# Token gathers placed ahead of the scatters, a bfloat16 one-hot table, and the final sums moved into the experts' stage

## The chip, the core and the metric

The kernel runs on one core of one Trainium2 chip. The metric is device microseconds of one execution. The core has five engines that run their own instruction streams and meet at semaphores: PE (TensorE, matrix products; PEld is its loading of weights), DVE (VectorE), ACT (ScalarE), POOL (GpSimd) and SP (SyncE, which here only issues DMAs). ACT and POOL issue DMAs too; the indirect ones (gather and scatter by a list of rows) are POOL's.

## What is computed

A vision tower: patch tokens with layer norm, a recurrent cell over 38 steps, and one transformer block with attention and a mixture of experts. 32 images of 38 tokens are 1,216 tokens of 256 numbers. Only the last part matters here:

```python
def _moe(x, w_router, wg, wu, wd):
    xf = x.reshape(-1, E)
    probs = softmax(xf @ w_router)
    topw, topi = top_k(probs, 2)                 # 2 of 8 experts
    topw = topw / sum(topw)
    combine = sum(one_hot(topi, 8) * topw[..., None], axis=1)
    g = silu(einsum('td,xdh->txh', xf, wg))      # 256 -> 704
    u = einsum('td,xdh->txh', xf, wu)
    eo = einsum('txh,xhd->txd', g * u, wd)       # 704 -> 256
    return einsum('txd,tx->td', eo, combine)
y = h + _moe(_rmsnorm(h, g2), ...)
```

## The kernel before

The program is a row of stages, each a block of instruction streams with a barrier of all engines at its end: front, scan (the recurrent cell), cell output, rotary, attention, router, experts, combine. Tokens lie in 10 tiles of 128 rows (NT = 10, the last rows are padding); each has 2 picks of an expert, so there are 20 picks of 128 (PICKS).

**Router stage.** It starts the loads of all expert weights (SP, 17 MB), norms the tokens, finds the two experts of each, and sorts the picks by expert into 26 tiles of 128 slots (TILES), each tile belonging to one expert. For each slot a list, `of_slot`, holds the row of its token and the row for its result. The list comes from a product with one-hot rows: DVE compares the place of each pick with 0 to 127 (`rows`, L1345, four operations of five picks each), writes the slot's tile times the token's place and number (`value`, L1341 and L1342), and PE sums 20 products of `rows` and `value` in PSUM (L1219). DVE then copies the table (L1356) and works the list out in a chain of short operations that ends in the cast of L1363 (`places_ready`). Meanwhile ACT's queue has stored the normed tokens into `x_rows` in DRAM (L1241, ten stores, semaphore `x_out`). POOL waits for `places_ready` and for all of `x_out` and gathers the tokens of tiles 0 and 1 (L1372).

**Experts' stage.** For each of the 26 tiles: gather 128 tokens (POOL), transpose them (PE, L1421; ACT copies, L1480), gate and up products (PE, L1443, in two halves), silu (ACT, L1496), their product (DVE, L1512), transposes of this hidden value (PE, L1434; ACT copies), down products (PE, L1456), a copy out of PSUM into `y_tile` (DVE, L1518), and a scatter of the 128 results into `y_rows` in DRAM (POOL, L1410). PE is pipelined by hand. Turn c does, in this order: the transposes of the hidden value of tile c-1; the load of tile c's expert number into a register (`expert(c)`, L1425) and the gate and up products of tile c; the transposes of the tokens of tile c+1; the load of tile c-1's expert number and its down products. Turns 0 and 1 and the last three are written out, turns 2 to 23 are a loop. `x_tile` and `y_tile` have two buffers each, by the parity of the tile. Semaphores: `x_in` (one for each buffer) says that a gather has landed, `xt_done` counts the token transposes, `y_ready` the copies into `y_tile`, `y_out` (one for each buffer) the scatters that have landed. The DVE copy into a `y_tile` buffer waits for the scatter of two tiles ago. POOL's order is: gather of tile t+2 (after `xt_done` t+1: its buffer was just read), then the scatter of tile t (after `y_ready` t+1), and so on, at last a wait for all scatters.

**Combine stage.** SP loads the two result rows of each token, ten tiles (L1563); DVE adds them, weighted, to the residual in `h_all`, two operations for each tile (L1557); SP stores the sums to the output (L1566).

Of the kernel before, what the change touches and what calls it, by code (L numbers as in the profile page):

```python
# [9 lines left out]
BF16 = mybir.dt.bfloat16  # L10
ds = bass.ds

P = 128
# [3 lines left out]
E = 256  # L17
# [14 lines left out]
TOPK = 2  # L32
TILES = (TOKENS * TOPK + EXPERTS * (P - 1)) // P
# [1098 lines left out]
def router_stage(nc, d, ps, hh, const, c_in, wg, wu, wd, w_in, wd_in, w_hi, w_lo,  # L1132
# [7 lines left out]
    with Mem(nc, "router") as m:  # L1140
# [16 lines left out]
        hi, lo = slots[:, 0], slots[:, 1]  # L1157
        past, inside = m.sb("past_bound", [P, PICKS, TILES + 1]), m.sb("inside_tile", [P, PICKS, TILES])
        tile_of, in_tile = m.sb("tile_of", [P, PICKS]), m.sb("place_in_tile", [P, PICKS])
        rows = m.sb("row_of_pick", [P, PICKS, P])  # L1160
        value = m.sb("value_of_pick", [P, PICKS, 2, TILES])
        table = m.sb("slot_table", [P, 2, TILES])
        packed, empty, wrap = (m.sb(n, [P, TILES]) for n in ("slot_pick", "slot_empty", "slot_second"))
        places = m.sb("slot_places", [P, 2, TILES])
# [208 lines left out]
                            bounds_check=NT * P - 1, oob_is_err=False).then_inc(x_in[t % 2], 16)  # L1373


def experts_stage(nc, ps, wg, wu, wd, w_in, wd_in, tile_expert, of_slot, x, x_in, x_rows, y_rows, ident):


    HALF = HID // 2
    FULL = HID // P  # L1380
# [2 lines left out]
    with Mem(nc, "experts") as m:  # L1383
# [4 lines left out]
        (xt_done, xt_out, gu_done, g_ready, h_ready, ht_done, ht_out, y_done, y_ready) = (m.sem(n) for n in (  # L1388
            "xt_done", "xt_out", "gu_done", "g_ready", "h_ready", "ht_done", "ht_out", "y_done", "y_ready"))
        y_out = [m.sem(f"y_out{s}") for s in range(2)]  # L1390
        block = m.stack.enter_context(nc.Block())

        def cycles(eng, cycle):
# [6 lines left out]
            for c in range(TILES - 2, TILES + 1):  # L1400
                cycle(c, c % 2, False)

        @block.gpsimd
        def _(pool):
            for t in range(TILES):
                if t + 2 < TILES:
                    pool.wait_ge(xt_done, t + 1)
                    gather(pool, x, x_rows, of_slot, t + 2, x_in)
                pool.wait_ge(y_ready, t + 1)
                pool.indirect_dma_start(y_rows, bass.IndirectOffsetOnAxis(ap=of_slot[:, 1, t:t + 1], axis=0), y[:, t % 2], None,  # L1410
                                        bounds_check=PICKS * P - 1, oob_is_err=False).then_inc(y_out[t % 2], 16)
            for s in range(2):
                pool.wait_ge(y_out[s], 16 * (TILES // 2))

        @block.tensor
        def _(pe):
# [88 lines left out]
        def _(dve):  # L1505
# [30 lines left out]
                    cycle(2 * i + s, s, True)  # L1536
            for c in range(TILES - 2, TILES + 1):
                cycle(c, c % 2, False)


def combine_stage(nc, r, w_hi, w_lo, y_rows, out):

    with Mem(nc, "combine") as m:
        y = m.sb("y_picks", [P, NT, TOPK, E])
        added = [m.sem("added_hi"), m.sem("added_lo")]
        y_in = [m.sem(f"y_in{t}") for t in range(NT)]
        stored = m.sem("out_stored")
        block = m.stack.enter_context(nc.Block())

        @block.vector  # L1550
        def _(dve):
            for t in range(NT):
                dve.wait_ge(y_in[t], 16)
                for k, w in enumerate((w_hi, w_lo)):
                    if k:
                        dve.wait_ge(added[0], t + 1)
                    dve.scalar_tensor_tensor(out=r[:, t], in0=y[:, t, k], scalar=w[:, t:t + 1],  # L1557
                                             in1=r[:, t], op0=ALU.mult, op1=ALU.add).then_inc(added[k], 1)

        @block.sync  # L1560
        def _(sp):
            for t in range(NT):
                sp.dma_start(y[:, t], y_rows.rearrange("(k n q) e -> n q k e", k=TOPK, q=P)[t]).then_inc(y_in[t], 16)  # L1563
            for t in range(NT):
                sp.wait_ge(added[1], t + 1)
                sp.dma_start(out[t * P:(t + 1) * P], r[:, t]).then_inc(stored, 16)  # L1566
            sp.wait_ge(stored, 16 * NT)


def build(nc, d, out):  # L1570
# [4 lines left out]
    with nc.psum_tensor("ps", [P, 8, 512], F32) as ps, Mem(nc) as m:  # L1575
        ident = m.sb("ident", [P, P])
        h_all, xh_all = m.sb("h_all", [P, NT, E]), m.sb("xh_all", [P, NT, E])
        router_const = tuple((m.sb(name, shape), name) for name, shape in (
            ("w_router", [P, EC, EXPERTS]), ("g2_rows", [P, E]), ("rows_before", [P, P]), ("all_ones", [P, P]),
            ("valid_rows", [P, NT]), ("tile_starts", [P, TOKENS // P + 1]), ("tile_index", [P, TILES]), ("spare_slots", [P, 2, NT]),  # L1580
            ("row_places", [P, P]), ("tile_bounds", [P, TILES + 1]), ("pick_index", [P, PICKS]), ("own_place", [P, 1])))
        with Mem(nc) as rows:
            o_all = xh_all
            o_in = [rows.sem(f"o_in{i}") for i in range(NT)]
            out_weights, rotary_weights, attention_weights = (
                tuple((rows.sb(f"{name}_t", shape), name) for name, shape in group) for group in (
                    (("W_out", [P, EC, E]), ("g1", [P, EC])),
                    (("wq", [P, EC, E]), ("wk", [P, EC, E]), ("wq_perm", [P, EC, E]), ("wk_perm", [P, EC, E]),
                     ("cos", [P, T]), ("sin", [P, T])),
                    (("wv", [P, EC, E]), ("wo", [P, EC, E]), ("causal", [P, T]), ("head_mask", [P, HG]))))  # L1590
            out_in, rotary_in, attention_in = (rows.sem(n) for n in ("out_w_in", "rotary_w_in", "attention_w_in"))
            with nc.cleanup_on_exit(), Mem(nc) as cell:
                kbd = cell.sb("keys_by_group", [P, T, B8, B4, NH_CELL])
                qbd = cell.sb("queries_by_group", [P, T, B8, B4, NH_CELL])
                vrow = [cell.sb(f"v_row{s}", [VROWS, E], BF16) for s in range(2)]
                beta = [cell.sb(f"beta{s}", [P, B8 * E]) for s in range(2)]
                states = [cell.sb(f"state{a}", [P, B8 // 2 * E]) for a in range(2)]
                scan_const = tuple((cell.sb(name, shape, dt), name) for name, shape, dt in (
                    ("minus_part_rows", [VROWS, 2, P], BF16), ("same_head", [P, NH_CELL], F32)))
                row_in = [cell.sem("row_in0"), cell.sem("row_in1")]  # L1600
                beta_in = [cell.sem("beta_in0"), cell.sem("beta_in1")]
                zeroed, const_in = cell.sem("zeroed"), cell.sem("scan_const_in")
                front_stage(nc, d, ps, h_all, ident, [(t, name, const_in) for t, name in scan_const], kbd, qbd, v_rows,
                            beta_rows, vrow, beta, states, zeroed, row_in, beta_in)
                scan_stage(nc, d, ps, kbd, qbd, v_rows, beta_rows, o_all, vrow, beta, states, ident,
                           [t for t, _ in scan_const], const_in, row_in, beta_in, o_in,
                           [(t, name, arrived) for group, arrived in (
                               (out_weights, out_in), (rotary_weights, rotary_in), (attention_weights, attention_in))
                            for t, name in group])
            router_in, w_in, wd_in = (m.sem(n) for n in ("router_const_in", "gate_up_weights_in", "down_weights_in"))  # L1610
            xnT, qr, kr = (rows.sb(n, [P, EC, TOKENS]) for n in ("xnT", "q_rot", "k_rot"))
            cell_output_stage(nc, ps, o_all, o_in, h_all, xh_all, xnT, ident, *(t for t, _ in out_weights), out_in, y_rows)
            wq, wk, wq_perm, wk_perm, cos, sin = (t for t, _ in rotary_weights)
            rotary_stage(nc, ps, xnT, qr, kr, (wq, wk, wq_perm, wk_perm), cos, sin, rotary_in)
            attention_stage(nc, d, ps, xnT, qr, kr, *(t for t, _ in attention_weights), attention_in, h_all, xh_all, ident,
                            [(t, name, router_in) for t, name in router_const])
        w_hi, w_lo = m.sb("w_hi", [P, NT]), m.sb("w_lo", [P, NT])
        with Mem(nc) as experts:
            wg, wu = (experts.sb(n, [P, EXPERTS, EC, HID]) for n in ("expert_wg", "expert_wu"))
            wd = experts.sb("expert_wd", [P, EXPERTS, HID // P + 1, E])  # L1620
            tile_expert = experts.sb("tile_expert", [P, TILES], mybir.dt.int32)
            of_slot = experts.sb("token_and_pick_of_slot", [P, 2, TILES], mybir.dt.int32)
            x = experts.sb("x_tile", [P, 2, E])
            x_in = [experts.sem("x_in0"), experts.sem("x_in1")]
            router_stage(nc, d, ps, xh_all, [t for t, _ in router_const], router_in, wg, wu, wd, w_in, wd_in,
                         w_hi, w_lo, tile_expert, of_slot, x, x_in, x_rows, ident)
            experts_stage(nc, ps, wg, wu, wd, w_in, wd_in, tile_expert, of_slot, x, x_in, x_rows, y_rows, ident)
        combine_stage(nc, h_all, w_hi, w_lo, y_rows, out)


def host_layout(np, bf16, inp):
# [95 lines left out]
```

## Time and profile before

| | |
|---|---|
| three runs | 862.48, 862.60, 868.11 us, median 862.6 us |
| the profiled execution | 865.28 us; the profile's span in it 863.5 us |
| PE busy | 667.4 us, 77% of the span |
| DVE, ACT, POOL busy | 367.7, 291.3, 370.1 us |
| gate products, up products, down products | 71.6, 70.4, 79.0 us |
| one gather, one scatter on POOL | 1.04, 1.02 us |
| granted PE clock, mean | 0.896 of full speed (2.4 GHz) |

The busy times add up what an engine worked on, whether or not anything waited for it. A row of the timeline gives a start, a duration, the engine, the line, what is written from what, a count of merged instructions, and, in brackets, how long the engine stood idle before and which other work it then waited for; "issue" stands there where the profile shows nothing that it waited for. Matrix products overlap, and their ends are modelled, so starts are the safer numbers.

### The profile page before, as it was taken

The page shows a single profiled execution, that of the slowest core. Times are in us where ns is not written, and L with a number is a line of the kernel's source. Part 1 is how long each engine was busy: PE and PEld are TensorE (multiplying, and loading weights), DVE is VectorE, ACT ScalarE, POOL GpSimd, SP SyncE. Part 2 cuts the span into 40 slices and gives each one's busy share as a digit, 9 for nine tenths or more (in the row PEclk, how much of TensorE's full clock was granted, in tenths as well). Part 3 has the DMA queues.
Part 4 walks back from the last instruction along what each step waited for, and adds up shares of the span by engine and source line. Part 5 has one row for each costly group of instructions (what it writes and reads, how often), then busy time and mean ns, then how long its engine had stood idle before and what let it go on. Part 6 is the DMA issues. An engine that isn't in the chain of part 4 may idle for free. (4 is left out here: it accounts for less than half of the span.)

```text
span 863.5 us, 13381 instructions
## 1 busy us (share of the span) xinstructions
PE 667.4 (77%) x4620; PEld 421.1 (49%) x4621; DVE 367.7 (43%) x759; ACT 291.3 (34%) x603; POOL 370.1 (43%) x350
## 2 busy tenths in 40 slices
PE   5988668887887874596788884447999999999880
PEld 4655323333333333374577764434665665666550
DVE  2577746455555563534666745360111111111114
ACT  1443535445555555500445433102222122212210
POOL 4566669788988980025566600001221122112210
PEclk9999969799999996698899987557999999999995
DMA  8365379999999940000000004970000000000105
GB/s 291 101 164 137 99 183 222 223 216 228 215 215 215 216 91 20 1 1 19 1 2 0 0 0 159 435 294 19 23 32 24 24 20 29 25 24 23 25 6 183
DMA packets 47028, 90.73 MB, mean 105 GB/s; under 512 B 17733, under 2 KB 35302, under 8 KB 41992
## 3 DMA queue, kind: packets, MB, share of 16 engines
q1 hardware_dynamic: 43048, 82.94, 35.9%
q0 software_dynamic: 2496, 5.91, 2.2%
q10 hardware_dynamic: 1440, 1.31, 0.4%
q8 instruction: 26, 0.43, 0.2%
q14 instruction: 18, 0.15, 0.1%
HBM read 76.24 MB, written 13.50 MB: 104 GB/s over the span
## 5 line engine op out<-in xcount | busy, mean ns | idle before, releaser
L557 POOL TENSOR_TENSOR new_state<-beta,state 128x1024 f32<-128x1024 f32 x76 | 178.7, 2365 | 33.6 <-DMA beta<-beta_rows 21.6
L603 DVE TENSOR_TENSOR new_state<-new_state,ps 128x1024 f32<-128x1024 f32 x76 | 92.8, 1221 | 86.1 <-PE ps L635 50.8
L564 ACT ACTIVATE state<-new_state 128x1024 f32<-128x1024 f32 x76 | 80.3, 1057 | 100.9 <-DVE new_state L603 100.9
L1410 POOL DMA_INDIRECT y_rows<-y_tile,token_and_pick_of_slot x26 | 26.4, 1015 | 196.4 <-DVE y_tile L1518 196.4
L1456 PE MATMUL ps<-expert_wd,hiddenT 128*128 (+1 forms) x312 | 79.0, 395 | 11.9 <-issue 10.8
L1512 DVE TENSOR_TENSOR hidden<-ps,gate 128x352 f32<-128x352 f32 x52 | 27.3, 524 | 140.1 <-ACT gate L1496 140.1
L635 PE MATMUL ps<-delta,keys_turned 32*128 32x256 f32 x608 | 58.1, 450 | 33.3 <-DVE delta L598 33.1
L1443 PE MATMUL ps<-expert_wg,xT_tile 128*128 x208 | 71.6, 467 | 0.6 <-ACT xT_tile L1480 0.6
L1456 PEld LDWEIGHTS ps<-expert_wd,hiddenT 128*128 128x128 f32 (+1 forms) x312 | 55.1, 189 | 31.6 <-issue 26.1
L1443 PE MATMUL ps<-expert_wu,xT_tile 128*128 x208 | 70.4, 462 | 0.0
L1372 POOL DMA_INDIRECT x_tile<-x_rows,token_and_pick_of_slot x26 | 26.9, 1036 | 96.9 <-DVE token_and_pick_of_slot L1363 85.7
L635 PEld LDWEIGHTS ps<-delta,keys_turned 32*128 32x128 f32 x608 | 27.4, 195 | 70.5 <-issue 68.8
L1496 ACT ACTIVATE gate<-ps 128x352 f32<-128x352 f32 x52 | 24.1, 463 | 89.8 <-PE ps L1443 89.8
L625 PE MATMUL ps<-state,queries_by_group 128*32 128x256 f32 x608 | 50.3, 404 | 1.8 <-ACT state L564 1.2
L617 PE MATMUL ps<-state,keys_by_group 128*32 128x256 f32 x608 | 51.6, 413 | 0.0
L1487 ACT ACTIVATE hiddenT<-ps 128x640 f32<-128x640 f32 x26 | 18.3, 703 | 97.6 <-PE ps L1434 97.6
L1443 PEld LDWEIGHTS ps<-expert_wu,xT_tile 128*128 128x128 f32 x208 | 40.0, 192 | 22.4 <-issue 0.7
L979 POOL TENSOR_TENSOR k_masked<-k_rot,head_mask_t 128x304 f32<-128x304 f32 x64 | 50.2, 815 | 0.0
L1443 PEld LDWEIGHTS ps<-expert_wg,xT_tile 128*128 128x128 f32 x208 | 38.1, 193 | 17.9 <-issue 1.7
L1518 DVE COPY y_tile<-ps 128x256 f32<-128x256 f32 x26 | 11.0, 424 | 80.1 <-PE ps L1456 80.1
L200 PE MATMUL ps<-tok_w,tok_x 128*128 128x256 f32 x120 | 31.7, 423 | 6.8 <-DMA tok_w<-in_tok_W 6.8
L915 POOL TENSOR_TENSOR q_rot<-rope_cos,rope_sin 128x304 f32<-128x304 f32 x8 | 6.7, 832 | 67.9 <-DVE rope_sin L905 67.9
(215 smaller groups left out, 1116.7 us busy)
## 6 DMA issues: line engine op xcount, KB each, us to landing
beta<-beta_rows SPq DMA_DIRECT2D x38, 1024.0 KB, 15.7
expert_wd<-in_wd SPq DMA_DIRECT2D x1, 6144.0 KB, 35.4
expert_wg<-in_wg SPq DMA_DIRECT2D x8, 704.0 KB
expert_wu<-in_wu SPq DMA_DIRECT2D x8, 704.0 KB
beta_rows<-betas SPq DMA_DIRECT2D x40, 128.0 KB, 2.3
tok_x<-in_xT SPq DMA_DIRECT2D x10, 384.0 KB, 4.5
y_picks<-y_rows SPq DMA_DIRECT2D x10, 256.0 KB, 4.9
v_rows<-v_parts SPq DMA_DIRECT2D x10, 192.0 KB, 2.2
```

Source lines behind the costliest of these rows:

```text
L200: mm = pe.matmul(ps[:, XW + i % 2, 0:E], x[:, i % RING, c, :], w[:, c, :], start=(c == 0), stop=(c == DC - 1))
L557: pool.tensor_tensor(Tb[a][:], beta[t % AHEAD][:, HALF * W * a:HALF * W * (a + 1)], S[a][:], ALU.mult).then_inc(t_ready[a], 1)
L564: act.activation(S[a][:], Tb[a][:], ACT.Tanh).then_inc(s_ready[a], 1)
L603: dve.tensor_tensor(tb, tb, ps[:, U:U + HALF, W * a:W * a + W], ALU.subtract).then_inc(a_ready[a], 1)
L617: mm = pe.matmul(ps[32 * b:32 * b + 32, R + a, 0:W], columns(kbd, t, HALF * a + b), S[a][:, W * b:W * b + W], start=False, stop=True)
L625: mm = pe.matmul(ps[32 * b:32 * b + 32, O, W * a:W * a + W], columns(qbd, t, HALF * a + b), S[a][:, W * b:W * b + W], start=True, stop=True)
L635: mm = pe.matmul(ps[:, U + b, W * a:W * a + W], kts[rows, t % 2, a, :], D[a][rows, :], start=True, stop=True)
L979: mul = pool.tensor_tensor(km[:, s, c, k], keys.broadcast_to([P, HG, T]), mask.broadcast_to([P, HG, T]), ALU.mult)
L1372: pool.indirect_dma_start(x[:, t % 2], None, x_rows, bass.IndirectOffsetOnAxis(ap=of_slot[:, 0, t:t + 1], axis=0), bounds_check=NT * P - 1 ...
L1443: mm = pe.matmul(ps[:, bank + k, 0:HALF], xT[:, s, i * P:(i + 1) * P], w[:, ds(e, 1), i, k * HALF:(k + 1) * HALF].rearrange("q a n -> q (a ...
L1456: mm = pe.matmul(ps[:, Y, 0:E], hT[0:w, 1 - s, j, :], wd[0:w, ds(e, 1), j, :].rearrange("q a n -> q (a n)"), start=(j == 0), stop=(j == FULL))
L1512: dve.tensor_tensor(h[:, s, k * HALF:(k + 1) * HALF], ps[:, U + k, 0:HALF], g[:, s, k * HALF:(k + 1) * HALF], ALU.mult).then_inc(h_ready, 1)
```

## The change

Four things differ.

1. In the experts' stage POOL first gathers tiles 2 and 3, and then, for each t, gathers tile t+4 before it scatters tile t. A gather of tile t waits for `xt_done` t-1: the transposes of tile t-2, the last reader of its buffer. There are still two buffers.
2. `rows` and `value`, the two sides of the table product, are bfloat16 and no longer float32. The numbers in them are whole and at most 127.
3. The combine stage is gone as a stage. Its loads and stores stand in SP's stream of the experts' stage, its sums at the end of DVE's. SP itself waits for all scatters (`y_out`) before the first load.
4. POOL's own wait for the scatters, at the end of its stream, is gone.

```diff
@@ router_stage
-        rows = m.sb("row_of_pick", [P, PICKS, P])
-        value = m.sb("value_of_pick", [P, PICKS, 2, TILES])
+        rows = m.sb("row_of_pick", [P, PICKS, P], BF16)
+        value = m.sb("value_of_pick", [P, PICKS, 2, TILES], BF16)
...
@@ experts_stage
+        picks = m.sb("y_picks", [P, NT, TOPK, E])
+        added = [m.sem("added_hi"), m.sem("added_lo")]
+        pick_in = [m.sem(f"pick_in{t}") for t in range(NT)]
+        stored = m.sem("out_stored")
...
+        @block.sync
+        def _(sp):
+            for s in range(2):
+                sp.wait_ge(y_out[s], 16 * (TILES // 2))
+            for t in range(NT):
+                sp.dma_start(picks[:, t], y_rows.rearrange("(k n q) e -> n q k e", k=TOPK, q=P)[t]).then_inc(pick_in[t], 16)
+            for t in range(NT):
+                sp.wait_ge(added[1], t + 1)
+                sp.dma_start(out[t * P:(t + 1) * P], r[:, t]).then_inc(stored, 16)
+            sp.wait_ge(stored, 16 * NT)
+
         @block.gpsimd
         def _(pool):
+            def ahead(t):
+                if t < TILES:
+                    pool.wait_ge(xt_done, t - 1)
+                    gather(pool, x, x_rows, of_slot, t, x_in)
+
+            ahead(2)
+            ahead(3)
             for t in range(TILES):
-                if t + 2 < TILES:
-                    pool.wait_ge(xt_done, t + 1)
-                    gather(pool, x, x_rows, of_slot, t + 2, x_in)
+                ahead(t + 4)
                 pool.wait_ge(y_ready, t + 1)
...
-            for s in range(2):
-                pool.wait_ge(y_out[s], 16 * (TILES // 2))
...
@@ experts_stage, end of DVE's stream
+            for t in range(NT):
+                dve.wait_ge(pick_in[t], 16)
+                for k, w in enumerate((w_hi, w_lo)):
+                    if k:
+                        dve.wait_ge(added[0], t + 1)
+                    dve.scalar_tensor_tensor(out=r[:, t], in0=picks[:, t, k], scalar=w[:, t:t + 1],
+                                             in1=r[:, t], op0=ALU.mult, op1=ALU.add).then_inc(added[k], 1)
```

POOL's stream at the start of the experts' stage, before: the two gathers of the router stage, the end of that block, and the stage's first gather (tile 2) and scatter (tile 0; `y_rows` from `y_tile`), which alternate from there on, with three scatters in a row at the end.

```order
L1180 UNCONDITIONAL_BRANCH
L1372 DMA x_tile<-x_rows,token_and_pick_of_slot 128x256 x2
L59 UNCONDITIONAL_BRANCH
L1403 UNCONDITIONAL_BRANCH
L1372 DMA x_tile<-x_rows,token_and_pick_of_slot 128x256
L1410 DMA y_rows<-y_tile,token_and_pick_of_slot 2560x256
```

The same place after the change:

```order
L1180 UNCONDITIONAL_BRANCH
L1372 DMA x_tile<-x_rows,token_and_pick_of_slot 128x256 x2
L59 UNCONDITIONAL_BRANCH
L1418 UNCONDITIONAL_BRANCH
L1372 DMA x_tile<-x_rows,token_and_pick_of_slot 128x256 x3
L1430 DMA y_rows<-y_tile,token_and_pick_of_slot 2560x256
```

Three gathers (tiles 2, 3 and 4) now stand before the first scatter; then they alternate as before, and five scatters stand at the end.

DVE's stream at the end of the experts' stage, before: the last products of gate and up (`hidden`), the last copies out of PSUM (`y_tile`), the end of the block, the start of the combine block, and the first two of the 20 sums into the residual (`h_all`).

```order
L1518 COPY y_tile<-ps 128x256
L1512 TENSOR_TENSOR hidden<-ps,gate 128x352 x2
L1518 COPY y_tile<-ps 128x256 x2
L59 UNCONDITIONAL_BRANCH
L1550 UNCONDITIONAL_BRANCH
L1557 SCALAR_TENSOR_TENSOR h_all<-y_picks,w_hi,h_all 128x256
L1557 SCALAR_TENSOR_TENSOR h_all<-y_picks,w_lo,h_all 128x256
```

The same place after the change:

```order
L1536 COPY y_tile<-ps 128x256
L1530 TENSOR_TENSOR hidden<-ps,gate 128x352 x2
L1536 COPY y_tile<-ps 128x256 x2
L1562 SCALAR_TENSOR_TENSOR h_all<-y_picks,w_hi,h_all 128x256
L1562 SCALAR_TENSOR_TENSOR h_all<-y_picks,w_lo,h_all 128x256
```

The block end and the block start between the last copy and the first sum are gone; the sums are the same.

## Rows read from the trace of the kernel before

**Rows 1.** The page's head.

```profile
span 863.5 us, 13381 instructions
```

**Rows 2.** Stretches (start:end, length, PE busy, PE clock, DMA share, GB/s).

```profile
604.81:827.36 222.55, 206.27 (x830) 1.00 0.08 25
827.36:835.68 8.32, 8.32 (x35) 1.00 0.00 0
```

**Rows 3.** Waits from 590 on (engine, line, waited for: us, times, longest).

```profile
PE ps L1456 <- issue: 10.8, 23, 0.6
PE ps L1421 <- DMA x_tile<-x_rows,token_and_pick_of_slot: 5.4, 7, 1.0
PEld ps L1443 <- issue: 1.0, 4, 0.2
```

**Rows 4.** Timeline, one turn of the loop.

```profile
701.69 1.02 POOL L1410 DMA_INDIRECT y_rows<-y_tile,token_and_pick_of_slot  x1 [6.99 <-DVE y_tile L1518]
...
703.01 1.03 POOL L1372 DMA_INDIRECT x_tile<-x_rows,token_and_pick_of_slot  x1 [0.30 <-issue]
...
704.62 1.35 PE L1443 MATMUL ps<-expert_wu,xT_tile 128*128 x4
...
705.84 0.44 PE L1421 MATMUL ps<-ident,x_tile 128*128 128x128 f32 x2
...
706.79 3.05 PE L1456 MATMUL ps<-expert_wd,hiddenT 128*128 x12 [0.52 <-issue]
...
709.77 0.87 PE L1434 MATMUL ps<-ident,hidden 128*128 128x128 f32 x6
```

**Rows 5.** Timeline, turn 1 (written out, ahead of the loop) and its gather.

```profile
588.47 1.00 POOL L1372 DMA_INDIRECT x_tile<-x_rows,token_and_pick_of_slot  x1 [3.90 <-PE ps L1421]
...
600.53 1.35 PE L1443 MATMUL ps<-expert_wu,xT_tile 128*128 x4
...
601.71 0.38 PE L1421 MATMUL ps<-ident,x_tile 128*128 128x128 f32 x2
...
601.93 2.95 PE L1456 MATMUL ps<-expert_wd,hiddenT 128*128 x12
```

**Rows 6.** Timeline, end of the router stage and PE's start.

```profile
569.48 3.02 DVE L1345 TENSOR_TENSOR row_of_pick<-place_in_tile,row_places 128x640 f32<-128x640 f32 x4
...
570.44 8.75 PE L1219 MATMUL ps<-value_of_pick,row_of_pick 128*128 128x52 f32 x40 [10.57 <-DVE row_of_pick L1345]
...
579.30 0.21 DVE L1356 COPY slot_table<-ps 128x52 f32<-128x52 f32 x1 [5.68 <-PE ps L1219]
...
580.85 0.19 DVE L1363 CAST token_and_pick_of_slot<-slot_places 128x52 int32<-128x52 f32 x1
...
581.95 1.30 POOL L1372 DMA_INDIRECT x_tile<-x_rows,token_and_pick_of_slot  x1 [85.67 <-DVE token_and_pick_of_slot L1363]
...
587.03 0.66 PE L1421 MATMUL ps<-ident,x_tile 128*128 128x128 f32 x2 [7.84 <-PEq L59]
```

**Rows 7.** One line: the scan's bfloat16 weight loads (duration min/median/max ns).

```profile
L612 PEld LDWEIGHTS ps<-v_row,minus_part_rows x76: 94/96/153, 114.1 to 317.6; 96*128 96x128 bf16 x76
```

**Rows 8.** Tile x_rows from 540 to 590; then ACT's DMA queue, 578 to 579.

```profile
L1241 ACTq DMA_DIRECT2D x_rows<-xh_all x10: 344/444/471, 548.1 to 552.4; - x10
...
DMA to landing us min/median/max: 2.8/11.0/26.2
...
q10 hardware_dynamic: 8, 0.01, 2.1%
```

**Rows 9.** Stretch with the clock's rise (columns: five engines' busy time, PE clock, DMA).

```profile
590.00:592.00 2.00, 2.00 (x5) 1.16 (x4) 0.00 (x0) 0.00 (x0) 0.00 (x0) 0.61 0.23 66
```

**Rows 10.** Timeline, last scatter and first result load; landing time of that scatter.

```profile
841.88 0.98 POOL L1410 DMA_INDIRECT y_rows<-y_tile,token_and_pick_of_slot  x1 [3.85 <-DVE y_tile L1518]
...
848.55 5.37 SPq L1563 DMA_DIRECT2D y_picks<-y_rows  x10
...
DMA to landing us min/median/max: 2.1/2.1/2.1
```

More of the change, by code:

```diff
@@ L1373, in gather, with experts_stage @@
                             bounds_check=NT * P - 1, oob_is_err=False).then_inc(x_in[t % 2], 16)
-def experts_stage(nc, ps, wg, wu, wd, w_in, wd_in, tile_expert, of_slot, x, x_in, x_rows, y_rows, ident):
+def experts_stage(nc, ps, wg, wu, wd, w_in, wd_in, tile_expert, of_slot, x, x_in, x_rows, y_rows, ident,
+                  r, w_hi, w_lo, out):
     HALF = HID // 2
@@ L1538, in _ @@
                 cycle(c, c % 2, False)
[L1541 to L1551, printed above, removed]
             for t in range(NT):
-                dve.wait_ge(y_in[t], 16)
+                dve.wait_ge(pick_in[t], 16)
                 for k, w in enumerate((w_hi, w_lo)):
@@ L1556, in _ @@
                         dve.wait_ge(added[0], t + 1)
-                    dve.scalar_tensor_tensor(out=r[:, t], in0=y[:, t, k], scalar=w[:, t:t + 1],
+                    dve.scalar_tensor_tensor(out=r[:, t], in0=picks[:, t, k], scalar=w[:, t:t + 1],
                                              in1=r[:, t], op0=ALU.mult, op1=ALU.add).then_inc(added[k], 1)
[L1560 to L1567, printed above, removed]
 def build(nc, d, out):
@@ L1626, in build @@
                          w_hi, w_lo, tile_expert, of_slot, x, x_in, x_rows, ident)
-            experts_stage(nc, ps, wg, wu, wd, w_in, wd_in, tile_expert, of_slot, x, x_in, x_rows, y_rows, ident)
-        combine_stage(nc, h_all, w_hi, w_lo, y_rows, out)
+            experts_stage(nc, ps, wg, wu, wd, w_in, wd_in, tile_expert, of_slot, x, x_in, x_rows, y_rows, ident,
+                          h_all, w_hi, w_lo, out)
 def host_layout(np, bf16, inp):
```

## The prediction

> **What bounds the kernel now.** I read the page first: one execution spans 863.5 us [rows 1]. Of it I take the experts' stage, where most of the change lies, by PE's turns; turn c transposes the hidden values of tile c-1, multiplies gate and up of tile c, transposes the tokens of tile c+1 and multiplies down for tile c-1. Cut at the hidden transposes of turns 2 and 25, the view by stretches gives 23 turns in 222.55 us, 9.68 us a turn, PE busy 206.27 us of it at a granted clock of 1.00; the turn after them, the only one with gate and up products but no token transposes, takes 8.32 us without a gap [rows 2]. PE therefore sets the stage, and what is to be had is its gaps. The view of waits names them [rows 3]: PE's transposes of the gathered tokens wait 5.4 us for the gather, in 7 turns, at most 1.0 us in one; the down products behind them wait 10.8 us in 23 "issue" gaps, for nothing that the profile shows.
>
> The timeline shows why [rows 4]. POOL issues the scatter at 701.69, and the gather only behind it, at 703.01. The token transposes start 2.8 us after that issue, at 705.84. The last gate/up group starts at 704.62 and hands over after 1.18 us (the spacing of such groups; the 1.35 us shown has a modelled end), so at 705.80: the data is hardly late. But the down products start 0.95 us after the transposes, at 706.79. Two transposes need 0.22 us, as turn 1 shows: there the gather was issued at 588.47, 13 us ahead, and PE goes 600.53, 601.71, 601.93 without a gap [rows 5]. So the rest of the 0.95 is the load of the expert's number into a register (it stands between transposes and down products in the program); it is hidden when the transposes go straight through, and laid bare when they wait. From the gate/up group to the down products turn 1 takes 1.40 us, the loop turn 2.17.
>
> **Gathers ahead.** The new POOL order puts the gather of tile t+4 in front of the scatter of tile t. There are still two token buffers, so it waits for the transposes of tile t+2, which PE runs in the same turn as, but ahead of, the down products of tile t; the scatter's own trigger is the copy behind these products. So the gather's wait ends before the scatter's, and POOL has about 3 us between the two for an issue of 1.0 us. The gather then has two turns, some 17 us, for about 3. Both waits on it and the laid-bare register load should go. A clean turn is 8.32 us plus 0.22 for the two transposes, 8.54. 23 x 8.54 = 196.4, against 222.55: **26.1 us** saved. Lower bound: the difference seen in one ordinary turn, 0.77 x 23 = 17.7, plus the 5.4 us of waits in the seven late turns: 23.1. I take 26.1, since the turn without transposes is gap-free from end to end. POOL itself has room (2.1 us busy in a turn); the scatters keep their place behind the y copy, and the copy two tiles later needs the scatter only some 17 us on. Earlier gathers meet no other DMA than a scatter.
>
> What does a waiting instruction hold up? Here the row says: whatever follows the transposes, the register load too, by 0.73 us (0.95 - 0.22). The Trainium skill, Advanced Engine Details and Errata, Sequencer and Instruction Queues (Sequencer Loop), says that an engine's instruction waits for its semaphore in the engine's queue, while control instructions are executed and others read. By that rule alone the register load would not hang on the wait, the gap would have another cause and stay, and the saving here would be about 6 us in place of 26.1 (the first rival below works this case out from rows). Turn 1, the one turn that has both and no wait, speaks for the row's reading.
>
> **One-hot table in bfloat16.** Before, the 20 table products are 40 PE records, 8.75 us from 570.44, and DVE stands still for 5.68 us until 579.30; then eight short operations lead to the slot list, and the first gather starts at 581.95, 0.91 us after the list is complete at 581.04 [rows 6]. In bfloat16 I expect one record for each product. The nearest row is the scan's bfloat16 weight load, 0.094 to 0.153 us [rows 7]: 20 x 0.1 = 2 us; upper bound 20 x 0.219 = 4.4, a record as long as before. DVE builds the rows until 572.5 and is free at 573.62 (579.30 less the 5.68), so the table lies in PSUM between 573.6 and 574.9 and the list is complete between 575.4 and 576.7 (1.74 us of chain). If bfloat16 made the four row comparisons twice as long (3 us more), the list would still be there by about 578.5. That would be up to 5.6 us. But POOL's gather has a second wait, which is not seen before because it ends earlier: the normed tokens must lie in x_rows. Their ten stores are issued from 548.1 to 552.4 on ACT's queue, while the expert weights fill the DMA engines, and the longest takes 26.2 us to land: 552.4 + 26.2 = 578.6; the queue's last 8 packets are indeed found between 578 and 579 [rows 8]. Nothing in the change touches them. So the stall moves from the table to these stores: the gather starts at 578.6 + 0.9 = 579.5 and not at 581.95, **2.4 us** saved. Bounds: 0 if the stores land 2.4 us later, 5.6 if they land early. What follows (second gather, block change, PE's first transposes at 587.03) hangs on POOL and moves along. The clock: PE begins at 1.2 GHz, and a granted clock of 0.61 over 590 to 592 puts the rise to 2.4 GHz near 591.6, 4.6 us after PE's start [rows 6, 9]. If it rises at the same moment as now, 2.4 us more run at half speed, 1.2 us lost; if at once, 2.3 us gained. I take nothing for it.
>
> **Final sums inside the stage.** The last scatter is issued at 841.88 and lands 2.1 us later, at 844.0; the first load of the results is issued at 848.55 [rows 10]. The 4.6 us between are POOL's wait, the end of one block and the start of another. In the new kernel SP itself waits for the scatters, standing in the same block, with nothing ahead of it, so its load can go at 844.0 plus a short wake-up; I allow 0.2 us. Saved: **4.4 us**; bounds 2.2 (half is a wake-up I don't see) and 4.6. The 20 sums, 10 loads and 10 stores are the same and the stage's end is again one block end. The 10 loads are still issued after all scatters, so none overlaps with PE.
>
> **Sum.** 26.1 + 2.4 + 4.4 = 32.9. The profiled execution took 865.28 us, 1.8 more than its span: 832.4. The three runs shown have a median of 862.6 (862.48 to 868.11), 2.7 below the profiled one; from it the sum gives 829.7. If the 2.7 us are more late gathers, which go away, the first number holds, else the second. I say **831.0**.
>
> **Rivals.**
> *The gap stays (the register load is not hidden in the loop).* The loop has one more address instruction than turn 1 ahead of the transposes, and turn 1 is one turn only. Against it: in the same loop the other register load, behind the hidden transposes, leaves no gap ("issue" ahead of the gate and up products is 1.0 us in all, 4 times) [rows 3]. Then only the lateness goes: 5.4 us in the seven late turns and 0.04 (705.80 to 705.84) in each of the 16 others, 6.0 in the stage and 12.8 in all: 831.0 + 20.1 = 851.
> *The table was not the last wait, nor are the stores (they land early).* 5.6 in place of 2.4: 828. It lies inside the range.
> *Slower: POOL's new order starves the y copy.* A gather's wait now stands ahead of each scatter. If it ended after the scatter's own trigger, the scatter would come late, its y buffer would stay taken, and DVE's copy, then PE, would wait. The price is nothing until a scatter starts some 14 us after its copy (two turns of 8.54 less about 3 for the landing); beyond that each turn grows by the excess. If each turn grew by 1.9 us (the 0.95 and a wait of 1.0, as in the latest turns now), 44 more: 875; slower by 1% begins at 1.8 us a turn (8.6 + 32.9, over 23). Against it: the transposes at 705.84 precede the copy that the scatter follows, in every turn, by program order.
> *Nothing is gained in the stage because the gather is late all the same.* It would need a landing of 17 us, against about 3.
>
> **How the numbers follow.** About 1% (8.6 us) is what a measurement of this kernel can tell from no change. Forecast, 825 to 838: 0.77; the gap stays, wholly or in part, 838 to 854: 0.16, a quarter of it below 842; lateness stays and the time is within 1%: 0.04; slower: 0.03. Range 825 to 842: the low end is 829.7 less 3.2 (early stores) and less part of the clock's 2.3; the high end is 832.4 plus 3.0 (lower bound of the stage), 2.4 (no gain from the table), 2.2 (block end) and 1.2 (clock). It leaves out about 0.2. Faster: 0.93, same 0.04, slower 0.03.
>
> **What would show it.** In the changed profile: no wait of the token transposes for the gather in the loop, down products 0.22 us after them, and 23 turns in about 196 us (the forecast); transposes on time but a gap of about 0.7 behind them (first rival); the table's products done by 575, DVE's list by 577, POOL's first gather near 579.5 and waiting for a DMA (right on the stores), or near 576 to 577 (early stores); first result load about 2.3 us after the last scatter's issue; y copies waiting for scatters (slower). It would be wrong above all if a register load costs PE its gap with or without a wait.

## The result, and the profile after

The changed kernel has a median of 831.41 us (826.59 to 837.10, four runs), the kernel before 864.34 us (862.48 to 868.11, four runs, one more than was shown ahead). The ratio is 0.9616, 95% interval 0.954 to 0.9693: faster by 33 us. The forecast was 831.0. Of six later executions of the changed kernel (825.84 to 841.31 us) the longest is in a slower state and is left out of what is compared below.

The page's head of the changed kernel:

```profile
span 824.5 us, 13329 instructions
...
PE 643.9 (78%) x4600; PEld 409.5 (50%) x4601; DVE 366.4 (44%) x759; ACT 289.8 (35%) x603; POOL 370.5 (45%) x350
```

The profiled execution happens to be the shortest of the four (826.59 us), and the one of before was among its longer ones. So the two spans, 863.5 and 824.5, differ by 39.0 us, and only a walk from one landmark to the next tells where that lies:

| stretch | before, us | after, us | difference |
|---|---|---|---|
| start to DVE's first row comparison (no edit in it) | 569.48 | 563.20 | -6.28 |
| to PE's first token transposes | 17.55 | 15.09 | -2.46 |
| to the hidden transposes of turn 2 | 17.78 | 18.05 | +0.27 |
| turns 2 to 24 | 222.55 | 196.57 | -25.98 |
| turn 25 to the last scatter's issue | 14.52 | 14.52 | 0.00 |
| to the first result load | 6.67 | 2.13 | -4.54 |
| to the end | 14.95 | 14.94 | -0.01 |

The edited stretches give 32.7 us; 6.3 us lie where nothing was edited, and are no effect of the change (below).

**Turns.** The stretches of PE's turns, as in [rows 2]:

```profile
596.34:792.91 196.57, 196.57 (x829) 1.00 0.08 27
792.91:801.24 8.33, 8.33 (x36) 1.00 0.00 0
```

PE is busy for the whole 196.57 us. The waits (engine, line, waited for: us, times, longest), against [rows 3]:

```profile
POOL x_tile L1372 <- PE ps L1439: 104.9, 24, 6.7
...
PEld ps L1474 <- issue: 9.9, 27, 1.3
...
PEld ps L1439 <- issue: 3.9, 25, 0.2
```

The token transposes (now L1439) have no row for the gather any more, and PE has none of "issue" ahead of the down products (L1474). What is left are idle times of the weight loading (PEld), while PE itself is busy throughout. It is now POOL that waits for the transposes, 104.9 us, and PE's turns show no cost of it. One turn, against [rows 4]:

```profile
609.15 1.35 PE L1461 MATMUL ps<-expert_wu,xT_tile 128*128 x4
...
610.33 0.38 PE L1439 MATMUL ps<-ident,x_tile 128*128 128x128 f32 x2
...
610.55 2.95 PE L1474 MATMUL ps<-expert_wd,hiddenT 128*128 x12
...
611.49 1.03 POOL L1372 DMA_INDIRECT x_tile<-x_rows,token_and_pick_of_slot  x1 [4.25 <-PE ps L1439]
...
613.43 0.88 PE L1452 MATMUL ps<-ident,hidden 128*128 128x128 f32 x6
...
614.77 1.01 POOL L1430 DMA_INDIRECT y_rows<-y_tile,token_and_pick_of_slot  x1 [2.25 <-DVE y_tile L1536]
```

The last group of gate and up products, transposes and down products start 1.18 and 0.22 us apart. The gather goes out 1.2 us after the transposes that freed its buffer, and the scatter behind it waits for nothing but its own y copy.

**Router's end**, against [rows 6]:

```profile
563.20 3.02 DVE L1345 TENSOR_TENSOR row_of_pick<-place_in_tile,row_places 128x640 bf16<-128x640 f32 x4
...
566.29 0.40 PE L1219 MATMUL ps<-value_of_pick,row_of_pick 128*128 128x52 bf16 x5 [0.34 <-DVE row_of_pick L1345]
...
567.38 0.21 DVE L1356 COPY slot_table<-ps 128x52 f32<-128x52 f32 x1
...
568.93 0.19 DVE L1363 CAST token_and_pick_of_slot<-slot_places 128x52 int32<-128x52 f32 x1
...
573.24 1.30 POOL L1372 DMA_INDIRECT x_tile<-x_rows,token_and_pick_of_slot  x1 [79.03 <-DMA x_rows<-xh_all]
...
578.29 0.66 PE L1439 MATMUL ps<-ident,x_tile 128*128 128x128 f32 x2 [11.61 <-PEq L59]
```

The table's copy no longer waits for PE, and the list is complete at 569.12, 5.92 us after the first comparison and no longer 11.56. But the gather starts only at 573.24, and its bracket names the new releaser: the stores into `x_rows`. Their last issue is at 546.1, the longest takes 26.2 us to land, and 546.1 + 26.2 = 572.3 lies 0.9 us ahead of the gather.

**Tail**, against [rows 10]:

```profile
807.43 0.98 POOL L1430 DMA_INDIRECT y_rows<-y_tile,token_and_pick_of_slot  x1 [3.90 <-DVE y_tile L1536]
...
809.56 4.99 SPq L1412 DMA_DIRECT2D y_picks<-y_rows  x10
```

### The profile page after: what moved, and what is told of

Same layout as the page of the kernel before. It is cut to its first block and busy times, and to the rows that moved or that the text cites. A ratio compares the mean times of both kernels' runs of the same rounds, so it can differ in the third digit from the quotient of the medians.

```text
span 824.5 us, 13329 instructions
## 1 busy us (share of the span) xinstructions
PE 643.9 (78%) x4600; PEld 409.5 (50%) x4601; DVE 366.4 (44%) x759; ACT 289.8 (35%) x603; POOL 370.5 (45%) x350
## 3 DMA queue, kind: packets, MB, share of 16 engines
q0 software_dynamic: 2496, 5.91, 2.3%
## 5 line engine op out<-in xcount | busy, mean ns | idle before, releaser
L1372 POOL DMA_INDIRECT x_tile<-x_rows,token_and_pick_of_slot x26 | 26.8, 1032 | 184.2 <-PE ps L1439 104.9
L1474 PE MATMUL ps<-expert_wd,hiddenT 128*128 (+1 forms) x312 | 76.8, 388 | 1.0 <-ACT hiddenT L1507 1.0
L1474 PEld LDWEIGHTS ps<-expert_wd,hiddenT 128*128 128x128 f32 (+1 forms) x312 | 55.1, 189 | 15.5 <-issue 9.9
```

What stands on the lines that cost most here:

```text
L1372: pool.indirect_dma_start(x[:, t % 2], None, x_rows, bass.IndirectOffsetOnAxis(ap=of_slot[:, 0, t:t + 1], axis=0), bounds_check=NT * P - 1 ...
L1474: mm = pe.matmul(ps[:, Y, 0:E], hT[0:w, 1 - s, j, :], wd[0:w, ds(e, 1), j, :].rearrange("q a n -> q (a n)"), start=(j == 0), stop=(j == FULL))
```

## The experiments

Totals of this kernel scatter by some 11 us from execution to execution (826 to 837 for the changed kernel), so the readings below are stretches inside one profile. Each of the first four runs below is a single execution, and its total proves nothing by itself: the table alone came out 12.3 us under the kernel before, with a stretch that is only 2.1 us shorter.

### One part at a time: the gathers

POOL's order alone, with `ahead` as in the change:

```diff
             for t in range(TILES):
-                if t + 2 < TILES:
-                    pool.wait_ge(xt_done, t + 1)
-                    gather(pool, x, x_rows, of_slot, t + 2, x_in)
+                ahead(t + 4)
```

> The kernel before with POOL's new order alone (gathers four tiles ahead of the scatter), the table in float32 and the combine stage as before. My theory: the 23 turns 2 to 24 take 196 to 197 us in place of 222.6, down products start 0.22 us after the token transposes, and nothing else moves: from DVE's first row comparison to PE's first token transposes 17.6 us as before, from the last scatter's issue to the first result load 6.7 us as before. Rival (the gain in the stage needs the other parts, or the gap behind the transposes has another cause): 216 us or more.

Measured: 835.12 us, beside 868.97 us for the kernel before on the same chip. Turns 2 to 24, as a stretch (PE busy and clock behind it):

```profile
600.53:797.11 196.58, 196.58 (x830) 1.00 0.09 27
```

To the first token transposes 17.58 us, last scatter to first load 6.67 us: both as before. The order of POOL alone gives the whole 26 us of the stage.

### One part at a time: the table

```diff
-        rows = m.sb("row_of_pick", [P, PICKS, P])
-        value = m.sb("value_of_pick", [P, PICKS, 2, TILES])
+        rows = m.sb("row_of_pick", [P, PICKS, P], BF16)
+        value = m.sb("value_of_pick", [P, PICKS, 2, TILES], BF16)
```

> The kernel before with the bfloat16 table alone. My theory (the stores of the normed tokens end last): the slot list is complete about 5.5 us earlier after the first row comparison (5.9 us in place of 11.6), but from that comparison to PE's first token transposes it takes 15.1 us in place of 17.6, 2.5 less; the turns stay at 222 us (217 to 226, by how many gathers are late). Rival (the table ended last and the stores came in time by chance of one execution): 12.0 us to the first token transposes, 5.6 less.

Measured: 856.64 us. The timeline of the router's end:

```profile
563.48 3.02 DVE L1345 TENSOR_TENSOR row_of_pick<-place_in_tile,row_places 128x640 bf16<-128x640 f32 x4
...
569.20 0.19 DVE L1363 CAST token_and_pick_of_slot<-slot_places 128x52 int32<-128x52 f32 x1
...
573.66 1.30 POOL L1372 DMA_INDIRECT x_tile<-x_rows,token_and_pick_of_slot  x1 [79.12 <-DMA x_rows<-xh_all]
...
578.91 0.66 PE L1421 MATMUL ps<-ident,x_tile 128*128 128x128 f32 x2 [11.96 <-PEq L59]
```

The list comes 5.91 us after the first comparison, PE's transposes 15.43 us after it: 2.1 us less than before, not 5.6. The turns take 222.12 us. The stores, not the table, end last, as in the changed kernel.

### One part at a time: the final sums

The end of the program alone, with SP's loads and stores and DVE's sums as in the change:

```diff
+        @block.sync
+        def _(sp):
+            for s in range(2):
+                sp.wait_ge(y_out[s], 16 * (TILES // 2))
...
-        combine_stage(nc, h_all, w_hi, w_lo, y_rows, out)
```

> The kernel before with the final sums moved into the experts' stage alone; gathers and table as before. My theory: from the last scatter's issue to the first result load 2.1 us in place of 6.7, from that load to the end 14.9 as before, turns 222 us (217 to 226) as before. Rival (the block change is only moved, SP's load or the end of the program pays it): the sum of both, 21.6 us, stays.

Measured: 858.69 us, turns 222.01 us. Last scatter and first result load (six of the ten loads lie in the window shown):

```profile
838.15 0.98 POOL L1425 DMA_INDIRECT y_rows<-y_tile,token_and_pick_of_slot  x1 [3.85 <-DVE y_tile L1531]
...
840.28 2.94 SPq L1412 DMA_DIRECT2D y_picks<-y_rows  x6
```

2.13 us between them. From the load to the end this execution took 16.3 us where 14.9 was expected, so the sum of both fell from 21.6 to 18.4 and not to 17.1. The changed kernel has the same code there and took 14.94 us, its repeat 14.45, so the 1.4 us are most likely scatter and not the move's price: here DVE's third pair of sums waits 1.98 us for a result load to land. As stretches the three parts are worth 26.0, 2.1 to 2.5 and 4.5 us, and they add up to about the changed kernel's 32.7.

### What the gap behind the transposes is

The kernel before, with one line moved in PE's turn, so that the expert's number is loaded ahead of the transposes that wait for the gather:

```diff
+                if loop or 1 <= c:
+                    e = expert(c - 1)
                 if loop or c + 1 < TILES:
                     turn_x(c + 1, 1 - s, ...)
                 if loop or 1 <= c:
-                    e = expert(c - 1)
                     pe.wait_ge(ht_out, c)
```

> The kernel before with one move in PE's stream: the load of the expert's number for the down products stands ahead of the token transposes that wait for the gather, and no longer behind them. POOL's order, the table and the combine stage are as before, so the gather is as late as before. My theory (the gap of 0.7 us is the load, held up behind the wait): down products 0.2 to 0.3 us after the transposes in place of 0.95, the 23 turns about 206 us (222.6 less 23 x 0.73) though the transposes still wait for the gather; so about two thirds of the gain of the new order without it. Rival (a wait in PE's queue costs a restart, or the load costs its time wherever it stands): 0.95 us and about 222 us stay.

Measured: turns 2 to 24 take 206.23 us, first as a stretch, then one turn of the timeline, then the remaining wait inside these turns:

```profile
608.54:814.77 206.23, 201.08 (x829) 1.00 0.09 27
```

```profile
683.82 1.35 PE L1443 MATMUL ps<-expert_wu,xT_tile 128*128 x4
685.10 0.44 PE L1421 MATMUL ps<-ident,x_tile 128*128 128x128 f32 x2
685.37 2.98 PE L1457 MATMUL ps<-expert_wd,hiddenT 128*128 x12
```

```profile
PE ps L1421 <- DMA x_tile<-x_rows,token_and_pick_of_slot: 5.1, 7, 0.9
```

The wait for the gather is what it was (5.1 us in 7 turns, 5.4 in 7 before), and yet 16.3 of the 26 us are gone: the down products start 0.27 us after the transposes and not 0.95. So most of what the new POOL order brings is not the gather's lateness but the register load that lateness had exposed, and 16.3 us could have been had by moving one line of PE's stream. The other 9.7 us are the lateness itself and the rest of the gap.

### What holds the stores of the normed tokens

On DMA queue 1 (SP's) lie the expert weights, on queue 10 (ACT's) the stores. The changed kernel, 556 to 560 us (packets, MB, share of 16 engines):

```profile
q1 hardware_dynamic: 39, 1.92, 111.6%
q10 hardware_dynamic: 38, 0.04, 2.7%
```

The two queues move packet for packet in turn (39 and 38), but a packet of the down weights has 48 KB (they are one DMA, 48 KB in a row for each partition) and one of the stores 1 KB. In the 4 us from 568 on, when the weights are nearly through (19 packets), the stores move 680. So the weights were cut:

```diff
-            sp.dma_start(wd[:], d["wd"]).then_inc(wd_in, 16)
+            for e in range(EXPERTS):
+                sp.dma_start(wd[:, e], d["wd"][:, e]).then_inc(wd_in, 16)
...
-            pe.wait_ge(wd_in, 16)
+            pe.wait_ge(wd_in, 16 * EXPERTS)
```

> The changed kernel with the down weights loaded by eight DMAs, one for each expert, in place of one: 6 KB in a row for each partition instead of 48 KB; same bytes, same queue, same place in SP's stream. My theory (the stores of the normed tokens end last because their 1 KB packets take turns with 48 KB packets): they land before the slot list is complete, POOL's first gather follows the list by 0.9 us and starts 6.8 us after DVE's first row comparison in place of 10.0, PE's first token transposes come 11.9 us after it in place of 15.1; turns and tail as in the changed kernel; in all 3.2 us less than it, about 828 us. Rival (the stores wait for the DMA engines' bytes as a whole, whatever the packets): 10.0 and 15.1 us stay and the time is that of the changed kernel.

Measured: 831.29 us, median of six (827.48 to 833.74), ratio to the kernel before 0.9603, interval 0.9561 to 0.9645. The total shows no gain over the changed kernel (below); the stretches do. The queues from 560 to 564 us of this kernel, and its router's end:

```profile
q1 hardware_dynamic: 266, 1.41, 85.1%
q10 hardware_dynamic: 269, 0.24, 17.7%
```

```profile
570.03 3.02 DVE L1346 TENSOR_TENSOR row_of_pick<-place_in_tile,row_places 128x640 bf16<-128x640 f32 x4
...
575.76 0.19 DVE L1364 CAST token_and_pick_of_slot<-slot_places 128x52 int32<-128x52 f32 x1
...
576.87 1.30 POOL L1373 DMA_INDIRECT x_tile<-x_rows,token_and_pick_of_slot  x1 [78.91 <-DVE token_and_pick_of_slot L1364]
...
582.06 0.66 PE L1440 MATMUL ps<-ident,x_tile 128*128 128x128 f32 x2 [8.55 <-PEq L59]
```

The two queues still take turns, now at 7 times as many packets, and the gather follows the list: 6.84 us after the first comparison, transposes 12.03 after it, 3.1 us better than the changed kernel. The longest landing of a store falls from 26.2 to 21.8 us. The stores were the bound, and the one long load its cause. Eight DMAs in place of one changed both the number of DMAs and the length of the packets; that it is the length is read from the packet counts, not tested by itself.

### The same kernels again, and where executions differ

> The changed kernel as it is, beside the run with the down weights in eight pieces. My theory: from DVE's first row comparison to PE's first token transposes 15.1 us, the 23 turns 196.6 us, from the last scatter to the first result load 2.1 us in this execution too, about 831 us; executions differ by up to 10 us, and they do so ahead of the first row comparison, where PE's granted clock is at half for some stretches of the attention stage in one execution and not in another. Rival for the differences (late gathers in the experts' stage, as I had it in the prediction): the 23 turns differ from 196.6 us by some microseconds.

Measured: 828.93 us, median of five (825.84 to 836.02); turns 196.57 us to the hundredth, 15.40 us to the first transposes, 2.13 in the tail. The rival falls: the turns do not scatter.

> The changed kernel with the down weights in eight pieces once more, beside the run with the filled gaps. My theory: again 6.8 us from the first row comparison to POOL's first gather and 12.0 to PE's first token transposes, median about 831 us, some executions with output products of 11.9 us and some with 8.9. Rival for the three microseconds gained ahead of the experts' stage (a chance of one execution): 10.0 and 15.1 us.

Measured: 828.83 us, median of six (825.17 to 836.75); 6.83 and 11.90 us. So the 3 us hold. The totals do not resolve them: the twelve executions of this kernel have a median of 830.9 us, the nine of the changed kernel 829.05.

Over the ten profiles the first row comparison, with nothing edited ahead of it save the load of the down weights and the fill, starts anywhere from 562.75 to 573.24 us. In three of them (before, number first, weights in eight pieces, the first time) the output products of the attention take 11.7 to 11.9 us and the comparison starts at 569.48, 573.24 and 570.03; in the seven others they take 8.9 us and it starts between 562.75 and 566.85. First the row of before, then that of the changed kernel:

```profile
509.15 2.85 PE L1033 MATMUL ps<-v_blocks,probs_t 128*64 128x32 f32 x32 [1.11 <-ACT probs_t L1062]
...
513.74 11.91 PE L1044 MATMUL ps<-wo_t,attnT 128*128 128x256 f32 x40 [0.53 <-ACT attnT L1058]
```

```profile
510.41 8.90 PE L1044 MATMUL ps<-wo_t,attnT 128*128 128x256 f32 x40 [0.53 <-ACT attnT L1058]
```

In the longer ones the granted clock is at 1.2 GHz for the first part of these products, right after short waits of PE; in the shorter ones at 2.4 GHz. The first 4 us of the products as a stretch (PE busy, its instructions, then the granted clock as a share of full speed), before and changed:

```profile
514.00:518.00 4.00, 4.00 (x10) 0.50 0.00 0
```

```profile
510.50:514.50 4.00, 4.00 (x19) 1.00 0.00 0
```

But PE's waits ahead of the output products are the same in all nine profiles without a fill (1.11, 0.52 and 0.53 us), in those where the clock stayed up too, so they alone do not decide it. The three longer executions differ from the others already 100 us earlier. DVE's first subtraction of the row maximum in the attention (L1113) takes 2.88 to 2.90 us in these three and 1.33 us in the seven others; before and changed:

```profile
412.09 2.88 DVE L1113 TENSOR_TENSOR scores<-scores,max 128x608 f32<-128x608 f32 x1
```

```profile
413.50 1.33 DVE L1113 TENSOR_TENSOR scores<-scores,max 128x608 f32<-128x608 f32 x1
```

Behind it PE waits 4.1 to 4.4 us for the first probabilities and not 2.88, and from the first score products to the output products pass 103.4 to 105.8 us and not 100.7 to 101.0. What stretches this one operation, and whether it leads to the lower clock at the end, is not shown.

The last run fills PE's waits at the end with transposes of the identity (8, 4 and 4 of them), on top of the weights in eight pieces:

```diff
+            def fill(n):
+                for _ in range(n):
+                    pe.transpose(ps[:, WO[1], 0:P], ident[:], ident[:])
...
+                if not loop and c == PAIRS:
+                    fill(8)
```

> The changed kernel with the down weights in eight pieces and, at the end of the attention stage, 16 transposes of the identity into a PSUM bank that nobody reads, ahead of the three waits of PE there (8, 4 and 4 of them, 0.9, 0.45 and 0.45 us in gaps of 1.3, 0.5 and 0.5 us); no value of the output depends on them. My theory (the executions differ because the granted clock falls to half at the end of the attention stage in some of them, after PE stood still there): the output products of the attention take 8.9 us in the profile, not 11.9, fewer executions are slow, and the median falls by 1 to 4 us below that of the kernel without the fill; first token transposes 12.0 us after DVE's first row comparison as without it. Rival (the clock falls whatever PE does in these short gaps): 11.9 us in some executions still, the same spread and median.

Measured: 827.76 us, median of six (823.89 to 831.85), ratio 0.9578, interval 0.9532 to 0.9625: the lowest median of all. The wait ahead of the output products is gone, and they take 8.90 us:

```profile
513.08 0.60 PE L994 MATMUL ps<-ident 128*128 128x128 f32 x4
513.77 8.90 PE L1053 MATMUL ps<-wo_t,attnT 128*128 128x256 f32 x40
```

But they take that in six of the nine profiles without the fill too, as in the run beside it, whose median is 1.1 us higher, inside the scatter; and this profile has the short first subtraction (1.33 us), as those six have. The run is inconclusive: it fits the theory and does not decide it. That the clock at the attention's end goes with 3 us of the differences is seen; that PE's waits there bring it down is not shown.

## Why the prediction came out, point by point

- **Sum.** 32.9 us forecast; the edited stretches give 32.7, the medians differ by 32.9. That the total is so close is partly chance, since either median moves by some microseconds from four runs to the next.
- **Gathers.** 26.1 us forecast, 25.98 found, and 26.0 alone. A clean turn is 196.57 / 23 = 8.55 us against 8.54: it could be read off before, since one turn without transposes and one with early tokens were in the trace. My lower bound (23.1) was not needed.
- **Register load.** The row's reading held, the rival "the gap stays" fell. With the wait still there and the load ahead of it, the gap shrinks to 0.27 us. One size in it was off: the first rival put the lateness alone at 6.0 us, but with the load ahead the turns still take 9.7 us more than clean ones. A reading of the Trainium skill, Advanced Engine Details and Errata, Sequencer and Instruction Queues (Sequencer Loop), by which this load, taken as a control instruction, would go on while the transposes wait in PE's queue does not fit: the down products start 0.95 us after late transposes with the load in between and 0.27 us with it ahead, and the measurement decides.
- **Table.** 2.4 us forecast, 2.46 found in the changed kernel, 2.15 in its repeat and 2.1 alone; the list was early by 5.6 us, as worked out. The step that made the difference was to ask what else the gather waits for. That wait has no row in the profile of before, because it had ended by then; only the landing times of the stores showed it.
- **Tail.** 4.4 us forecast, 4.54 found: SP needs next to no wake-up, its load is issued 2.13 us after the scatter, which alone took 2.1 us to land before.
- **Clock at PE's start.** Taken as nothing between 2.3 us gained and 1.2 us lost. The stretch from the first transposes to turn 2 grew by 0.27 us, which is inside its scatter (17.75 to 18.65 us over the ten profiles, whatever was edited).
- **Rivals.** No starved y copy: the scatter follows its copy as before. The early-stores rival needed an edit of the weights' DMA to come true, and then gave 3.1 us.
- **The step that missed** is in "Sum": "If the 2.7 us are more late gathers, which go away, the first number holds, else the second." The difference between executions is not late gathers. Turns 2 to 24 of the old order take 222.55, 222.12 and 222.01 us in three executions. What moves by 10 us is the time up to the first row comparison, 3 us of it with the granted clock at the attention's end and 2.4 to 5.1 us in the attention ahead of that; the rest was not traced. The middle that I took, 831.0, had no reason in this; the median of before, 862.6 from three runs, was itself 1.7 us low against four.

## What to carry to other kernels

Where a wait is followed by a load of a register, count the load into the price of the wait, and place such loads ahead of the waiting instruction: here that was 16 of 26 us. Before a chain is shortened, list every other condition of the instruction at its end and find when each was met; the earliest next one bounds the gain. DMAs on two queues took turns by packets here, so each 1 KB packet of the stores stood behind one of 48 KB; cutting the load into shorter rows cost nothing that the runs show. To say what a part is worth, compare landmarks inside profiles where totals scatter by more than the part.

## What was not expected

- The bfloat16 table products cost 0.08 us each (0.40 us for five, at 1.2 GHz), their 128x128 weight loads 0.052 us (0.26 for five), against 0.096 for the scan's 96x128 bfloat16 loads [rows 7] from which I had bounded them.
- Moving one line of PE's stream in the kernel before (206.23 us for the turns) comes within 10 us of gathering two tiles earlier.
- Ten executions differ by 10 us ahead of the experts' stage, and by less than 0.1 us in the turns once these no longer wait for a gather (196.57 or 196.58 us in all six profiles).
